# A deeper ring of split weights, buffers that share homes, and a new order of steps in a two-tile four-layer kernel

**Profile.** One profiled execution on the slowest core, in us unless ns is written; L12 is line 12 of the kernel. 1 busy time (PEld: TensorE's weight loads), 2 busy tenths in 40 slices (PEclk: granted clock), 3 DMA queues, 4 the chain that ended last, 5 costly groups with the idle time before them and its releaser, 6 DMA issues.

```text
span 174.4 us, 2846 instructions; the slowest of 8 cores (172.2 to 174.4 us)
## 1 busy us (share of the span) xinstructions
PE 155.3 (89%) x976; PEld 124.0 (71%) x976; DVE 108.1 (62%) x247; ACT 104.0 (60%) x216; POOL 110.4 (63%) x119
## 2 busy tenths in 40 slices
PE   6896999769998998697888999999999999999980
PEld 5583787658676876594657768878889888878850
DVE  6169775999999999997374467411012128375653
ACT  3486599999996888860235870734832446246311
POOL 8249999965594891951025997593999237919311
PEclk9999699999999999999999999999999999999999
DMA  4993855333013033084000454354357331200003
GB/s 131 206 312 141 239 179 188 124 120 122 4 60 120 4 124 117 4 286 197 4 0 0 144 191 160 113 176 185 111 182 202 110 120 21 100 0 6 0 0 120
DMA packets 6354, 20.14 MB, mean 116 GB/s; under 512 B 706, under 2 KB 1090, under 8 KB 6340
## 3 DMA queue, kind: packets, MB, share of 16 engines
q1 hardware_dynamic: 6340, 19.96, 35.2%
HBM read 19.43 MB, written 0.52 MB: 114 GB/s over the span
## 4 chain that ended last, share of the span: by engine, by line
PE 51%; DVE 19%; ACT 17%; issue 5%; DMA 4%; POOL 1%; SPq 1%; DVEq 0%; ACTq 0%
PE bank L330 27%; PE bank L954 10%; PE bank L338 7%; ACT probs L514 7%; PE bank L947 6%; DMA weights_raw<-w 4%; DVE weights_hi_lo L610 3%; ACT probs_hi L522 3%; DVE probs_lo L677 2%; DVE x L716 2%; DVE bn_stats L614 2%; ACT qT L505 2%; DVE minus_max L672 1%; ACT weights_hi_lo L469 1%; DVE powers L774 1%
## 5 line engine op out<-in xcount | busy, mean ns | idle before, releaser
L415 POOL TENSOR_TENSOR weights_hi_lo<-weights_raw,weights_hi_lo 128x512 fp32r<-128x512 f32 x63 | 79.9, 1292 | 15.7 <-ACT weights_hi_lo L469 14.7
L330 PE MATMUL bank<-weights_hi_lo,xT_hi_lo 128*128 128x512 f32 (+1 forms) x336 | 75.7, 365 | 2.9 <-DVE weights_hi_lo L610 1.0
L330 PEld LDWEIGHTS bank<-weights_hi_lo,xT_hi_lo 128*128 128x128 f32 x336 | 55.6, 192 | 14.7 <-DVE weights_hi_lo L610 2.3
L469 ACT ACTIVATE weights_hi_lo<-weights_raw 128x512 fp32r<-128x512 f32 x57 | 33.3, 622 | 3.9 <-PE bank L947 2.6
L514 ACT ACTIVATE probs<-bank,minus_max 128x128 f32<-128x128 f32 (+1 forms) x64 | 22.4, 448 | 0.2
L402 POOL TENSOR_TENSOR back_rstd<-back_mean_var,minus_half 128x1 f32<-128x1 f32 x8 | 4.4, 548 | 24.5 <-DVE back_mean_var L616 20.2
L954 PE MATMUL bank<-weights_hi_lo,hT_hi_lo 128*128 128x512 f32 x72 | 19.6, 396 | 0.0
L947 PE MATMUL bank<-weights_hi_lo,hT_hi_lo 128*128 128x512 f32 (+1 forms) x66 | 17.7, 399 | 0.0
L338 PE MATMUL bank<-constants_f,probs 128*128 128x128 f32 x96 | 14.8, 279 | 3.2 <-DVE probs_lo L677 1.7
L672 DVE TENSOR_REDUCE minus_max<-bank 128x2 f32<-128x512 f32 (+1 forms) x24 | 16.1, 683 | 2.5 <-PE bank L884 2.4
L522 ACT ACTIVATE probs_hi<-bank 128x512 f16<-128x512 f32 x24 | 14.4, 621 | 4.9 <-PE bank L338 2.7
(11 more groups left out here) (112 smaller groups left out, 217.0 us busy)
## 6 DMA issues: line engine op xcount, KB each, us to landing
weights_raw<-w SPq DMA_DIRECT2D x33, 512.0 KB, 3.4
weights_raw<-w SPq DMA_DIRECT2D x3, 256.0 KB, 4.5
x<-x SPq DMA_DIRECT2D x2, 256.0 KB, 5.3
late_rows<-rows SPq DMA_DIRECT2D x1, 512.0 KB, 4.9
out<-x SPq DMA_DIRECT2D x2, 256.0 KB, 2.1
constants_f<-cf SPq DMA_DIRECT2D x1, 147.5 KB, 3.2
constants_bf<-cb SPq DMA_DIRECT2D x1, 64.0 KB, 9.6
local_point<-rows SPq DMA_DIRECT2D x1, 64.0 KB, 5.6
```

The costliest lines, as they stand in the source:

```text
L330: ins = pe.matmul(bank, xT[t][:, a, k * P:(k + 1) * P], weight(name, k, b, per_pair), start=n == 0 and x == 0, stop=final and n == 3 and x ...
L415: pool.tensor_tensor(lo, full, hi.bitcast(F32), ALU.subtract).then_inc(w_lo, 1)
L469: act.activation(hi, full, ACT.Copy).then_inc(w_hi, 1)
```

**Timings so far.**

- time, median of 3 runs: 176.06 us (175.96 to 176.07)
- the profiled execution: 176.15 us, span 174.4 us on its slowest core (172.2 to 174.4)
- TensorE matmul busy: 155.3 us, 89% of the span
- VectorE, ScalarE, GpSimd busy: 108.1, 104.0, 110.4 us
- the chain that ended last: TensorE 51%, VectorE 19%, ScalarE 17%, waits on DMA 4%
- splits: high on ScalarE, low on GpSimd: 57 at 622 ns, 63 at 1292 ns

**Task.**

```python
x = x + _layernorm(_L0_attn_ref(_layernorm(x), w_qkv, b_qkv, w_dense, b_dense))      # 32 query heads of 16, 8 kv heads, RoPE, causal
x = x + _layernorm(_L0_ffn_ref(_layernorm(x), base_W, gate_W, lora_A, lora_B))       # base + top-2 of 28 rank-8 experts
x = x + _layernorm(_L1_attn_ref(_layernorm(x), up_w, gate_w, local_point, ...))      # power series of 6 orders, + silu gate/up/down, 1248 wide
x = x + _layernorm(_L1_ffn_ref(_layernorm(x), w12, b12, w3, b3))                     # silu(x1) * x2, 512 wide
```

**Change tried.** The ring gets 15 places for 13. Places 13 and 14 take over the home of the raw bias row and of the zeros of the warm-up products, so the first split into them waits for the bias split and for tile 1's k and v product. `hT_hi_lo1` moves into the home of `qT` (of tile 1), which is dead by then. `ORDER` is written anew throughout; shown are its opening and the stretch where tile 0 goes into the third block while tile 1 ends its attention.

```diff
-RAW, RING = 4, 13
+RAW, RING = 4, 15
...
-warm.0 stats.0 norm.0 xlo.0 w.0 xhi.0 warm.1 warm.2 warm.3 warm.4 w.0.1 bias.0 stats.1 move.0 bias.0.1 w.1 w.1.1
-warm.5 warm.6 warm.7 w.2 warm.8 w.2.1 evac.0 w.3 w.3.1 norm.1 warm.9 w.4 ropek.0 rope.0 w.4.1 lntr.0 warm.10
-warm.11 xhi.1 w.5 w.5.1 warm.12 xlo.1 warm.13 qlo.0 qhi.0 kkeep.0 kv.0 ropek.1 warm.20 warm.21 max.0 evac.1
...
-chi.1 cmul.23 tayin.0.1 ctx.23 hhi.0.1 tayin.0.2 clo.1 tayin.0.3 hlo.0.1 probt.22 pv.19 g.0 cen.1 probt.23 pv.20
-xhi.1.1 hhi.0.2 pv.21 bstat.1 back.1 g.0.1 tayt.0 pv.22 pv.23 g.0.2 g.0.3 ctxtr.1 dense.1 xlo.1.1 dense.1.1 w.16
-route.1 w.16.1 w.17 dense.1.2 hlo.0.2 dense.1.3 tayd.0 tayd.0.1 tayd.0.2 w.17.1 tayt.0.1 lntr.1.1 tayd.0.3
-moeh.1 moeh.1.1 moeh.1.2 moeh.1.3 base.1 base.1.1 hhi.1 w.18 hlo.1 base.1.2 moet.1 base.1.3 silu.0 bstat.1.1
-tayd.0.4 w.18.1 cen.1.1 moed.1 w.19 u.0 tayd.0.5 back.1.1 u.0.1 lntr.1.2 xlo.1.2 u.0.2 w.19.1 hmul.0 tayd.0.6
...
+stats.0 warm.0 warm.1 bias.0 norm.0 warm.2 warm.3 warm.4 w.0 warm.5 xhi.0 w.0.1 xlo.0 bias.0.1 stats.1 warm.6
+w.1 warm.7 warm.8 evac.0 w.1.1 w.2 warm.9 warm.10 w.2.1 move.0 w.3 w.3.1 norm.1 w.4 w.4.1 xhi.1 lntr.0 warm.11
+ropek.0 w.5 warm.12 rope.0 warm.13 xlo.1 move.1 qhi.0 kv.0 warm.20 qlo.0 max.0 kkeep.0 warm.21 max.1 ropek.1
+max.2 plo.0 warm.22 w.5.1 qkeep.0 warm.23 max.3 warm.14 rope.1 kv.0.1 plo.1 qkeep.0.1 max.4 kv.0.2 kv.0.3 plo.2
...
+tayin.0 powers.0 tayin.0.1 tayin.0.2 tayin.0.3 exp.22 cmul.15 xhi.0.2 probt.22 w.15.1 pv.19 phi.20 pv.20 phi.21
+exp.23 w.16 plo.22 plo.23 ctx.19 probt.23 phi.22 w.16.1 ctx.23 w.17 w.17.1 g.0 hlo.0.1 phi.23 g.0.1 hhi.0.1
+clo.1 cmul.19 pv.21 tayt.0 cmul.23 chi.1 g.0.2 bstat.1 u.0 w.18 back.1 cen.1 w.18.1 xhi.1.1 pv.22 hhi.0.2 pv.23
+w.19 u.0.1 ctxtr.1 u.0.2 w.19.1 w.20 tayt.0.1 xlo.1.1 dense.1 hlo.0.2 w.20.1 dense.1.1 route.1 silu.0 hlo.1
+dense.1.2 dense.1.3 g.0.3 hhi.1 tayd.0 u.0.3 tayd.0.1 hmul.0 w.21 w.21.1 bstat.1.1 lntr.1.1 w.22 w.22.1 cen.1.1
+tayd.0.2 tayd.0.3 hhi.0.3 back.1.1 xlo.1.2 moeh.1 moeh.1.1 moeh.1.2 moeh.1.3 powers.1 hlo.1.1 base.1 tayd.0.4
+xhi.1.2 base.1.1 base.1.2 moet.1 w.23 w.23.1 base.1.3 hlo.0.3 hlo.1.2 hmul.1 tayd.0.5 moed.1 g.0.4 silu.0.1
+hhi.1.1 htr.0 g.0.5 hmul.0.1 tayd.0.6 lntr.1.2 w.24 g.0.6 w.24.1 d.0 g.0.7 hlo.0.4 tayin.1 silu.1 w.25 g.1
+tayin.1.1 tayin.1.2 hhi.1.2 tayin.1.3 g.1.1 d.0.1 g.1.2 hmul.1.1 u.0.4 g.1.3 w.25.1 tayt.1 u.0.5 u.1 tayd.1
...
         raw = sb(top, "weights_raw", [P, RAW, 2 * H], F32)
+        with ExitStack() as opening:
+
+            sb(opening, "ring_front", [P, (RING - 2) * 4 * H], F32)
+            bias_raw = sb(opening, "bias_raw", [BROWS, NBIAS], F32)
+            idle = sb(opening, "warm_up_zeros", [P, H], F32R)
         ring = sb(top, "weights_hi_lo", [P, RING, 2, 2 * H], F32R)
         blate = sb(top, "bias_dense_out", [P, NBIAS - BDENSE], F32R)
         ones = sb(top, "ones_rows", [P, P], F32R)
-        bias_raw = sb(top, "bias_raw", [BROWS, NBIAS], F32)
         lp = sb(top, "local_point", [P, P], F32)
-        idle = sb(top, "warm_up_zeros", [P, H], F32R)
         probe = sb(top, "table_probe", [1, 8], F32)
         cf = sb(top, "constants_f32", list(cons_f.shape), F32)
         cb = sb(top, "constants_bf16", list(cons_b.shape), BF16)
         X = tiles(top, "x", [P, H], F32)
         xn = tiles(top, "x_normed", [P, H], F32)
         xT = tiles(top, "xT_hi_lo", [P, 2, H], F32R)
-        hT = tiles(top, "hT_hi_lo", [P, 2, H], F32R)
+        hT0 = sb(top, "hT_hi_lo0", [P, 2, H], F32R)
         st6 = tiles(top, "bn_stats", [P, 6], F32)
         mvf = tiles(top, "front_mean_var", [P, 3], F32)
         rsf = tiles(top, "front_rstd", [P, 1], F32)
@@ -210,6 +213,7 @@
 
         late_rows = sb(top, "late_rows", [P, LATE_ROWS], F32)
         z = tiles(top, "z", [P, H], F32)
+        hT = [hT0, sb(top, "hT_hi_lo1", [P, 2, H], F32R)]
 
         banks = [top.enter_context(nc.psum_tensor(f"bank{i}", [P, 512], F32)) for i in range(8)]
         Ob, Tb = banks[0:2], banks[2:4]
@@ -466,6 +470,10 @@
                     act.wait_ge(s_raw[i % RAW], 16 * (i // RAW + 1))
                 if i >= RING:
                     act.wait_ge(*last_use(i - RING))
+                elif i >= RING - 2:
+
+                    act.wait_ge(bias_done, 2)
+                    act.wait_ge(kv_done[1], 1)
                 act.activation(hi, full, ACT.Copy).then_inc(w_hi, 1)
 
             def xhi(t, n):
```

More of the change, by code:

```diff
@@ L69 @@
 ORDER = """
-warm.0 stats.0 norm.0 xlo.0 w.0 xhi.0 warm.1 warm.2 warm.3 warm.4 w.0.1 bias.0 stats.1 move.0 bias.0.1 w.1 w.1.1
-warm.5 warm.6 warm.7 w.2 warm.8 w.2.1 evac.0 w.3 w.3.1 norm.1 warm.9 w.4 ropek.0 rope.0 w.4.1 lntr.0 warm.10
-warm.11 xhi.1 w.5 w.5.1 warm.12 xlo.1 warm.13 qlo.0 qhi.0 kkeep.0 kv.0 ropek.1 warm.20 warm.21 max.0 evac.1
-max.1 qkeep.0 qkeep.0.1 w.6 w.6.1 max.2 w.7 plo.0 qkeep.0.2 w.7.1 warm.22 w.8 max.3 cmul.1 w.8.1 rope.1 exp.0
-kv.0.1 max.4 plo.1 exp.1 max.5 kv.0.2 ctx.1 plo.2 warm.23 warm.14 qlo.1 phi.0 warm.15 qkeep.0.3 max.6 warm.16
@@ L75 @@
[L75 to L89, removed]
@@ L90 @@
-probt.20 lntr.0.2 plo.21 scores.23 powers.0 cmul.19 move.1 plo.22 plo.23 probt.21 pv.18 tayin.0 phi.23 ctx.19
-chi.1 cmul.23 tayin.0.1 ctx.23 hhi.0.1 tayin.0.2 clo.1 tayin.0.3 hlo.0.1 probt.22 pv.19 g.0 cen.1 probt.23 pv.20
-xhi.1.1 hhi.0.2 pv.21 bstat.1 back.1 g.0.1 tayt.0 pv.22 pv.23 g.0.2 g.0.3 ctxtr.1 dense.1 xlo.1.1 dense.1.1 w.16
-route.1 w.16.1 w.17 dense.1.2 hlo.0.2 dense.1.3 tayd.0 tayd.0.1 tayd.0.2 w.17.1 tayt.0.1 lntr.1.1 tayd.0.3
-moeh.1 moeh.1.1 moeh.1.2 moeh.1.3 base.1 base.1.1 hhi.1 w.18 hlo.1 base.1.2 moet.1 base.1.3 silu.0 bstat.1.1
@@ new lines @@
+ropek.0 w.5 warm.12 rope.0 warm.13 xlo.1 move.1 qhi.0 kv.0 warm.20 qlo.0 max.0 kkeep.0 warm.21 max.1 ropek.1
+max.2 plo.0 warm.22 w.5.1 qkeep.0 warm.23 max.3 warm.14 rope.1 kv.0.1 plo.1 qkeep.0.1 max.4 kv.0.2 kv.0.3 plo.2
+w.6 max.5 w.6.1 warm.15 evac.1 warm.16 qkeep.0.2 exp.0 q.0 exp.1 phi.0 qlo.1 q.0.1 q.0.2 qkeep.0.3 q.0.3 warm.17
+lntr.1 kkeep.1 exp.2 phi.1 warm.18 ktr.0 q.1 kv.1 ctx.1 exp.3 max.6 w.7 phi.2 warm.19 plo.3 plo.4 qhi.1 kv.1.1
+kv.1.2 kv.1.3 qtr.0 qtr.0.1 qtr.0.2 qtr.0.3 w.7.1 w.8 scores.0 scores.1 max.7 exp.4 q.1.1 q.1.2 ctx.3 cmul.1
@@ new lines @@
+plo.5 w.8.1 max.8 phi.3 probt.0 scores.2 ktr.1 scores.3 ctx.5 exp.5 plo.6 phi.4 exp.6 cmul.3 max.9 plo.7 phi.5
+qkeep.1 q.1.3 probt.1 max.10 exp.7 scores.4 probt.2 ctx.7 pv.0 phi.6 plo.8 scores.5 pv.1 exp.8 phi.7 max.11
+probt.3 scores.6 qkeep.1.1 probt.4 qtr.1 exp.9 cmul.5 pv.2 plo.9 qkeep.1.2 phi.8 exp.10 w.9 phi.9 cmul.7
+scores.7 clo.0 w.9.1 chi.0 probt.5 max.12 pv.3 qtr.1.1 pv.4 max.13 exp.11 probt.6 phi.10 scores.8 pv.5 plo.10
+exp.12 w.10 exp.13 max.14 scores.9 probt.7 qkeep.1.3 scores.10 probt.8 orders.0 qtr.1.2 pv.6 w.10.1 bstat.0
@@ new lines @@
+phi.11 pv.7 scores.11 max.15 qtr.1.3 cen.0 w.11 probt.9 ctxtr.0 exp.14 probt.10 scores.12 phi.12 plo.11 dense.0
+w.11.1 back.0 scores.13 plo.12 exp.15 w.12 dense.0.1 dense.0.2 xlo.0.1 scores.14 dense.0.3 pv.8 max.16 w.12.1
+xhi.0.1 probt.11 scores.15 phi.13 w.13 pv.9 probt.12 phi.14 scores.16 lntr.0.1 exp.16 plo.13 probt.13 pv.10
+max.17 plo.14 route.0 ctx.11 scores.17 pv.11 phi.15 probt.14 moeh.0 max.18 moeh.0.1 moeh.0.2 w.14 moeh.0.3
+probt.15 scores.18 plo.15 pv.12 exp.17 hlo.0 w.14.1 probt.16 phi.16 hhi.0 pv.13 exp.18 exp.19 phi.17 max.19
@@ new lines @@
+plo.16 max.20 ctx.15 exp.20 base.0 base.0.1 pv.14 moet.0 phi.18 cmul.11 base.0.2 plo.17 bstat.0.1 max.21 cen.0.1
+phi.19 scores.19 probt.17 plo.18 pv.15 scores.20 max.22 base.0.3 moed.0 probt.18 scores.21 exp.21 probt.19 w.15
+back.0.1 plo.19 pv.16 scores.22 xlo.0.2 probt.20 pv.17 scores.23 max.23 lntr.0.2 pv.18 plo.20 probt.21 plo.21
+tayin.0 powers.0 tayin.0.1 tayin.0.2 tayin.0.3 exp.22 cmul.15 xhi.0.2 probt.22 w.15.1 pv.19 phi.20 pv.20 phi.21
+exp.23 w.16 plo.22 plo.23 ctx.19 probt.23 phi.22 w.16.1 ctx.23 w.17 w.17.1 g.0 hlo.0.1 phi.23 g.0.1 hhi.0.1
@@ new lines @@
+hhi.1.1 htr.0 g.0.5 hmul.0.1 tayd.0.6 lntr.1.2 w.24 g.0.6 w.24.1 d.0 g.0.7 hlo.0.4 tayin.1 silu.1 w.25 g.1
+tayin.1.1 tayin.1.2 hhi.1.2 tayin.1.3 g.1.1 d.0.1 g.1.2 hmul.1.1 u.0.4 g.1.3 w.25.1 tayt.1 u.0.5 u.1 tayd.1
+hmul.0.2 u.1.1 tayd.1.1 w.26 w.26.1 tayd.1.2 tayd.1.3 tayt.1.1 u.1.2 hlo.1.3 hlo.0.5 u.1.3 d.0.2 u.0.6 w.27
+hlo.1.4 tayd.1.4 w.27.1 w.28 silu.0.2 tayd.1.5 tayd.1.6 hhi.0.4 w.28.1 hhi.1.3 w.29 g.1.4 silu.1.1 u.0.7 htr.1
+g.1.5 w.29.1 g.0.8 w.30 u.0.8 w.30.1 hhi.0.5 htr.0.1 w.31 w.31.1 g.0.9 g.1.6 w.32 bstat.0.2 back.0.2 g.0.10
@@ new lines @@
+u.0.9 u.0.10 w.32.1 hhi.1.4 g.1.7 hmul.1.2 g.0.11 d.0.3 u.1.4 w.33 d.0.4 cen.0.2 u.1.5 d.1 u.1.6 u.0.11 d.0.5
+u.1.7 d.0.6 w.33.1 d.1.1 silu.1.2 hlo.1.5 xlo.0.3 htr.0.2 w.34 bstat.1.2 d.0.7 g.1.8 w.34.1 d.1.2 xhi.0.3 d.1.3
+htr.1.1 g.1.9 hhi.1.5 d.0.8 d.0.9 cen.1.2 xhi.1.3 d.1.4 back.1.2 move.1.1 u.1.8 u.1.9 g.1.10 g.1.11 xlo.1.3
+silu.0.3 u.1.10 hmul.0.3 d.1.5 u.1.11 hhi.0.6 lntr.0.3 hlo.0.6 d.1.6 htr.1.2 d.1.7 g.0.12 u.0.12 d.1.8 d.1.9
+move.0.1 silu.1.3 g.0.13 g.0.14 u.0.13 g.0.15 lntr.1.3 u.0.14 u.0.15 u.1.12 hmul.1.3 g.1.12 g.1.13 hlo.1.6
@@ L109 @@
```

(2 more changed lines are left out.)

**Estimate beforehand.** Limits by stretch: split weights in the opening, ScalarE and VectorE in the attention, TensorE in the second half. Sum: 176.06 - 1.5 (opening) - 1.1 (seam) + 0.7 (worse places) = 174.2 us, range 172.2 to 176.3.

**After the run.** The kernel takes 171.51 us (median of 4 runs, 170.31 to 171.66) against 176.06 us before. A run in which one die was over 1% longer at a lower clock, or which lay over 1.5% above the fastest of its kernel, is left out of the ratios given here.

A forecast was written before the change was run, and what follows sets the result against it.

The forecast's parts named there:

- The seam: Tile 0 entering the third block while tile 1 ends attention: a third of TensorE's 3.25 us idle time won, 1.1 us.
- The opening: Opening's split weights: earlier bias splits win half of about 3.1 us (0.92 + 2.14), 1.5 us, passed on through the attention.
- The 0.7 us set against the gains: Whole order of steps: 0.7 us lost to steps that the new list puts in worse places.
- Behind it TensorE is the limit, so what is won stays won: Behind the seam: TensorE is the limit, so the seam's 1.1 us stays won.
- The rival: Tile 1's last attention steps: pushed back by 2.3 us of half-splits on ScalarE, opening load-bound, end 177.5 us; slower 0.18.
- The ring itself: Seam: 15 places let pairs 16 and 17 be split earlier; late stretches hold nothing for the ring to give.

**Why the prediction was wrong.**

The forecast was 174.2 us, 1.9 us less than before; the kernel takes 4.5 us less. The main cause of the gain is that TensorE does tile 0's first up product while it waits for tile 1. With that product, and the step that needs it, put back behind tile 1's routing the kernel took 176.21 us, against 171.51 us with all of the change and 176.06 us before, and the stretch from tile 1's routing to the end went back from 74.8 to 75.0 us to 78.5 to 78.7 us on every core (78.6 to 78.8 before).

- **The seam, where tile 0 goes into the third block while tile 1 ends its attention, forecast at 1.1 us: wrong, and the step that failed.** The forecast took the 3.25 us in which TensorE stands idle between 75 and 100 us and allowed "perhaps a third", "since the subtractions, norms and routing of tile 1 still end where they did". The reason holds and the conclusion does not follow from it. Tile 1's routing does end no earlier, counted from tile 0's power series: 20.0 to 20.1 us before, 20.2 to 21.1 after. But behind it TensorE works almost without a break (idle for less than 0.1 us from 110 to 160 us on the slowest cores), so what counts is how much work is left at that point. By the two lists, 12 products of the up step and 3 of the power series more are done by the end of tile 1's low-rank product. At 0.23 us each (in the kernel before, nine of the power series took 2.07 us from the first start to that of the next step) that is 3.45 us. On the slowest cores TensorE's busy time behind the routing fell by 3.2 us, and the stretch is 3.9 us shorter. The gaps themselves shrank from 3.25 to 0.70 us on the slowest cores. The size of the gaps, not a third of it, was the estimate to make, once the work to fill them and its weights were known to be there.
- **The opening, forecast at 1.5 us, since the bias split would no longer hold up the first weight splits: the mechanism is right, the size near for most cores and too large for the one that counts.** The end of the opening (ScalarE's first write of `q_parts`) comes 1.9 us earlier in the median of the cores, and with the bias splits (and the shift of x between them) put back all of it is lost. That half would be won of some 3.1 us (0.92 us of bias split and 2.14 us by which the subtractions are stretched) was a guess. On the slowest cores of the two profiles it comes only 0.7 us earlier (23.2 to 22.5), as the new kernel's slowest core gets its first weights late (first split at 9.3 us, 6.4 to 7.7 on the others). With the splits put back the time was 172.5 us, 1.0 us more. That VectorE's four subtractions of the first weights stretch while GpSimd subtracts the bias is borne out: 5.00 us before, 3.95 us with GpSimd started 1.1 us ahead, on the same core. The Trainium skill, "SBUF — State Buffer", in the section "Summary: rules for kernel authors", says that of a VectorE operation with two inputs in SBUF and a GpSimd one that reads SBUF the second to issue blocks fully until the first is done. By that rule one subtraction is held for what is left of GpSimd's 2.4 to 2.8 us, and the trace agrees: the longest of the six first subtractions took 2.86 us before and 1.81 us after on core 4, where the median is 0.73.
- **The 0.7 us set against the gains, for steps in worse places: about the right size, for a reason that was not given.** The stretch from tile 0's power series to tile 1's routing is 0.2 to 1.1 us longer than before. On the cores where it grew by 0.7 us or more, ScalarE waits 1.52 to 1.86 us for the load of pair 17, whose split now stands ahead of tile 1's last attention step; on the others it waits 0.19 to 0.68 us. No run moved that split alone, so its share is read from the traces and not shown by a change.
- **"Behind it TensorE is the limit, so what is won stays won": right.** On all cores 3.6 to 4.0 us of it reach the end.
- **The rival, that the splits of pairs 16 and 17, moved ahead on ScalarE, push back tile 1's last attention steps and bring the end to 177.5 us: it happened in part, and did not outweigh the gain.** Its price was set by the two pairs' own splits, 2.3 us, which alone would make 178.4 us of 176.06. What the traces show is the wait for a load just named, and a stretch longer by at most 1.1 us. With the old order kept up to tile 0's up-gate product, and the new one from there, the same wait grew to 4.01 us on one core and the stretch there to 24.6 us. Up to tile 0's power series nothing was pushed back: from `q_parts` to there the median core needs 52.25 us where it needed 52.4.
- **The ring itself.** With the old order of steps the ring of 15 places runs at a ratio of 0.9999 (0.9972 to 1.0026) to the kernel before: it is what allows the new place of the up product, and by itself no gain.

On the slowest cores of the two profiles 0.6 us come from ahead of tile 1's routing and 3.9 us from behind it, 4.5 us in all. In the medians of the cores it is 1.8 and 3.8.

**What to carry to other kernels.**

In front of a stretch where one engine is the limit, the idle time of that engine can be worth its full length, if independent work and its operands can be brought there; it doesn't matter that the waits which make the gaps last as long as ever. A deeper buffer is worth what the order of steps makes of it, so look for the work that its two places let through, and price that work. A split that moves ahead in an engine's line takes the wait for its load along, and holds up whatever stands behind it. A gain in the opening that most cores have is paid out only as far as the last core has it.

**What the runs showed of the hardware.**

The gaps cost twice where they let TensorE's clock fall. With the up product put back, the granted clock in the 25 us from 75 us on was 1.00 on three cores, 0.93 on four and 0.86 on core 4, the slowest. Core 4 in stretches of 2 us (busy PE, PEld, DVE, ACT, POOL, clock, DMA share, GB/s):

```profile
78.00:80.00 2.00, 0.38 (x8) 0.27 (x8) 1.91 (x6) 0.54 (x2) 2.00 (x4) 0.98 0.65 256
80.00:82.00 2.00, 1.59 (x7) 1.36 (x7) 0.48 (x1) 0.43 (x1) 0.36 (x1) 0.50 0.65 219
82.00:84.00 2.00, 1.95 (x5) 1.49 (x5) 0.69 (x1) 0.17 (x1) 0.00 (x0) 0.50 0.11 43
84.00:86.00 2.00, 2.00 (x6) 1.52 (x5) 0.00 (x0) 0.00 (x0) 0.00 (x0) 0.50 0.03 8
86.00:88.00 2.00, 2.00 (x8) 1.59 (x8) 0.41 (x1) 0.35 (x1) 0.00 (x0) 0.81 0.00 0
```

After a stretch in which TensorE was busy for 0.38 of 2 us the clock is at half, the 1.2 GHz level, for over 6 us, and comes back to 2.4 GHz while TensorE works through. Tile 1's dense product falls into it, 12 products in TensorE's timeline of this core:

```profile
82.22 5.11 PE L332 MATMUL bank<-weights_hi_lo,xT_hi_lo 128*128 128x512 f32 x12
```

The same 12 took 3.02 us on core 5, 2.09 us less. From tile 0's power series to tile 1's routing the cores at a clock of 1.00 needed 20.3 to 20.6 us, those at 0.93 needed 21.6 to 22.0, and core 4 needed 23.6. On all cores of the new kernel it is 1.00 there. The Trainium skill, "TensorE: Matmul & The Clock Gate", section "What's actually happening", puts it so: "the default state is throttled, and activity releases the throttle", and the trace agrees with it, as the clock falls behind the gap and returns under work.

That the filled gaps keep the clock up is not shown. The kernel before did not pay for the same gaps: its clock was 1.00 there on all cores, with 3.25 to 3.60 us idle in the 25 us. And with the old order up to tile 0's up-gate product, and the up product in its new place, one core's clock fell to 0.50 all the same, after TensorE had been busy for 1.20 of 4 us.
